# Order of the downward pieces at the seams, and order of the last element's closing steps

**Profile.** How to read it: one execution, slowest core, us unless ns; L and a number is a source line. 1 busy time by engine, 2 the same in 40 slices (tenths; PEclk the granted TensorE clock), 3 DMA queues, 4 the chain that set the end, 5 groups by cost and what they waited for, 6 DMA issues and landing times.

```text
span 524.9 us, 8231 instructions
## 1 busy us (share of the span) xinstructions
PE 481.7 (92%) x3134; PEld 350.7 (67%) x3143; DVE 361.4 (69%) x897; ACT 243.7 (46%) x401; POOL 84.3 (16%) x123
## 2 busy tenths in 40 slices
PE   7778698999999989999999989999999889989975
PEld 4533235888874457879864467879854477879865
DVE  5598446648975678758975578668955668544577
ACT  4383464441028766740037767630048728530364
POOL 6273322000002312000002222000003110000111
PEclk9979888999999999999999999999999989999999
DMA  2720501600000004110000004000000000000000
GB/s 84 208 102 3 150 3 27 131 14 2 1 5 0 1 14 108 31 32 10 1 5 0 1 26 106 22 20 2 1 4 1 1 1 2 0 21 1 1 1 20
DMA packets 15710, 15.26 MB, mean 29 GB/s; under 512 B 4257, under 2 KB 14312, under 8 KB 15384
## 3 DMA queue, kind: packets, MB, share of 16 engines
q1 hardware_dynamic: 15128, 11.86, 9.1%
q0 software_dynamic: 544, 2.88, 1.6%
HBM read 11.73 MB, written 2.82 MB: 28 GB/s over the span
## 4 chain that ended last, share of the span: by engine, by line
PE 63%; DVE 19%; ACT 9%; issue 4%; POOL 3%; DMA 2%; POOLq 0%; DVEq 0%
PE ps L1200 13%; PE ps L994 7%; PE ps L995 7%; PE ps L996 7%; DVE negmax L1587 6%; PE ps L1134 6%; PE ps L1108 5%; PE ps L1040 4%; ACT hidT L749 4%; PE ps L1292 2%; DMA hidT<-in_L_ffn_w 2%; PE ps L1266 2%; POOL ln_s L618 2%; PE ps L1036 2%; DVE hidT L1695 1%
## 5 line engine op out<-in xcount | busy, mean ns | idle before, releaser
L1587 DVE TENSOR_REDUCE negmax<-ps 128x2 f32<-128x768 f32 (+3 forms) x88 | 97.8, 1126 | 15.7 <-PE ps L1040 14.1
L749 ACT ACTIVATE hidT<-ps 128x1024 f32<-128x1024 f32 x80 | 79.2, 1028 | 52.4 <-PE ps L1108 52.2
L1200 PE MATMUL ps<-down,hidT 128*128 128x128 f32 x768 | 98.5, 276 | 1.6 <-DVE hidT L1695 1.6
L1200 PEld LDWEIGHTS ps<-down,hidT 128*128 128x128 f32 x768 | 94.8, 191 | 3.3 <-DVE hidT L1695 2.0
L1695 DVE TENSOR_TENSOR hidT<-silu,ps 128x512 f32<-128x512 f32 x88 | 59.4, 685 | 39.1 <-PE ps L996 32.1
L780 ACT ACTIVATE silu<-ps 128x512 f32<-128x512 f32 x88 | 52.3, 598 | 55.7 <-PE ps L996 55.6
L618 POOL TENSOR_TENSOR ln_s<-ln_s,power 128x1 f32<-128x1 f32 (+2 forms) x33 | 23.8, 722 | 326.6 <-DVE ln_s L1534 248.4
L994 PE MATMUL ps<-x_hi,up_hi 128*128 128x512 f32 x176 | 71.4, 406 | 2.0 <-DVE x_lo L1649 1.1
L995 PE MATMUL ps<-x_lo,up_hi 128*128 128x512 f32 x176 | 69.5, 395 | 0.0
L996 PE MATMUL ps<-x_hi,up_lo 128*128 128x512 f32 x176 | 69.3, 393 | 0.0
L1040 PE MATMUL ps<-kstack,q_rest 96*128 96x256 bf16 (+2 forms) x192 | 51.6, 336 | 0.0
(11 more groups left out here) (257 smaller groups left out, 721.1 us busy)
## 6 DMA issues: line engine op xcount, KB each, us to landing
q_rest<-q_scr SPq DMA_DIRECT2D x12, 288.0 KB
hidT<-in_L_ffn_w POOLq DMA_DIRECT2D x2, 1408.0 KB, 8.6
down<-in_L_ffn_w SPq DMA_DIRECT2D x4, 320.0 KB, 3.9
q_scr<-qparts SPq DMA_DIRECT2D x12, 96.0 KB, 2.1
xin<-in_L_attn_x SPq DMA_DIRECT2D x4, 256.0 KB, 3.5
q_head<-q_scr SPq DMA_DIRECT2D x9, 96.0 KB
kstack<-k_scr SPq DMA_DIRECT2D x27, 32.0 KB
out<-y SPq DMA_DIRECT2D x3, 256.0 KB, 2.3
```

The costliest lines, as they stand in the source:

```text
L749: sc.activation(probs[:, slot(n), :].rearrange("p (a n) -> p a n", a=2), ps[:, pair:pair + 2, :], ACT.Exp, scale=SCALE0).then_inc(act_exp, 1)
L1200: last = mm(ps[:, DOWN_BANKS[t], cols(e)], hidT[:, EXPERT_TILES[e][j], cols(t)], down[:, e * (FULL + 1) + j, :], start=(e == 0 and j == 0) ...
L1587: ve.tensor_reduce(negmax[:, qt, h0:h0 + 2 * hn].rearrange("p (a h) -> p a h", a=2), ps[:, pair:pair + 2, 0:hn * n].rearrange("p a (h n) - ...
```

**Timings so far.**

| what | us |
|---|---|
| median of 3 runs | 527.57 (524.19 to 529.27) |
| the profiled execution: its own time | 526.8 |
| the profiled execution: its span | 524.9 |
| TensorE (PE) busy | 481.7 (92%) |
| VectorE (DVE) busy | 361.4 (69%) |
| ScalarE (ACT) busy | 243.7 (46%) |
| mean granted clock of TensorE | 0.979 |

**Task.**

```python
x = layernorm(x + L0_attn(x))          # 4 x 512 x 128, 16 query heads of 8, causal
x = layernorm(x + L0_ffn(x))           # 4 usable experts of width 704, top 2 mixed
x = layernorm(x + L1_attn(x))          # one head, 64 wide queries, causal
x = layernorm(x + L1_ffn(x))
# L0_ffn: h = silu(x @ w1[e]) * (x @ w3[e]);  y[e] = h @ w2[e];  out = sum_e cw[e] * y[e]
# L1_ffn: h = x @ W1 + b1
#         q = h + (cos(th)*wr + sin(th)*wi) * wi * sin(th + 0.1*h) * 0.1
#         out = relu(q) @ W2 + b2
```

**Patch.** Of the first token tile's eight downward pieces, the four with the first halves of the hidden rows now come ahead of the four with the second halves; the first four wait for 19 hidden tiles, and the 22nd is waited for before the fifth piece. At a seam two pieces stand ahead of the first scores, and none stands behind groups 0, 11 and 21 (before: none behind group 21). In the last element, x3 of the first half is scaled, transposed and split before the scores of groups 1 and 2; the first two hidden matmuls come before the transposition of the probabilities, and that of group 2 before the values of group 1. ScalarE loads the table of sines behind the first half's hidden outputs. The last sums and statistics of VectorE are interleaved with the activations. The numbers of the clock-keeping matmuls change.

```diff
@@ -130,6 +130,7 @@
 N_TAIL = 46
 
 DOWN_PIECES = NT * E * 2
+DOWN_FIRST, DOWN_SKIP = 2, (0, 11, 21)
 DOWN_EARLY, DOWN_LATE = 21, 24
 LN_STAGES = 4
 X3_EARLY = 3
@@ -958,14 +959,14 @@
             sc.activation(x2T[:, half_cols(1)], ps[:, TAIL_BANKS[1][0], 0:2 * P], ACT.Copy).then_inc(act_x2T, 1)
             tail_qk1_out(1)
             tail_v1_out(1)
+            tail_x3_out(0)
             exp1(LAST, 1)
-            tail_x3_out(0)
             exp1(LAST, 2)
-            load_table(ACT.Sin, 0)
             for f in range(NF):
                 tail_hidden_out(0, f)
+            load_table(ACT.Sin, 0)
+            tail_sines(0, 0)
             tail_x3_out(1)
-            tail_sines(0, 0)
             tail_sines(0, 1)
             tail_hidden_out(1, 0)
             tail_sines(0, 2)
@@ -1192,8 +1193,13 @@
             def experts_down(b, n):
 
                 t, e, half = n // (2 * E), n // 2 % E, n % 2
+                if t == 0:
+
+                    e, half = n % E, n // E
                 if n == 0:
 
+                    pe.wait_ge(dve_hid, NM * b + OUT_AT + 2)
+                elif n == E:
                     pe.wait_ge(dve_hid, NM * (b + 1))
                 for j in ((0, 1, 2), (3, 4, 5))[half]:
 
@@ -1350,10 +1356,14 @@
                     first_tiles()
                     pe.wait_ge(w_out, 32)
                 else:
+                    pieces = iter(range(DOWN_EARLY))
+                    for _ in range(DOWN_FIRST):
+                        experts_down(prev, next(pieces))
                     for j in range(NG):
                         scores_for_max(b, j)
-                        if j < DOWN_EARLY:
-                            experts_down(prev, j)
+                        if j not in DOWN_SKIP:
+                            experts_down(prev, next(pieces))
+                    assert next(pieces, None) is None
                     for n in range(DOWN_EARLY, DOWN_PIECES):
                         if n == DOWN_LATE:
                             transpose_max(b)
@@ -1481,21 +1491,20 @@
             keep_clock(2, 1)
             tail_qk(1)
             tail_v(1)
-            keep_clock(4, 1)
+            tail_x3T(0)
+            keep_clock(2, 1)
             scores1(LAST, 1)
             scores1(LAST, 2)
-            tail_x3T(0)
-            keep_clock(2, 7)
-            transpose_p1(LAST, 1)
-            keep_clock(2, 7)
-            values1(LAST, 1)
-            transpose_p1(LAST, 2)
             tail_hidden(0, 0)
             tail_hidden(0, 1)
+            transpose_p1(LAST, 1)
+            keep_clock(1, 7)
+            transpose_p1(LAST, 2)
+            values1(LAST, 1)
+            tail_hidden(0, 2)
             values1(LAST, 2)
-            tail_hidden(0, 2)
             tail_hidden(0, 3)
-            keep_clock(3, 7)
+            keep_clock(7, 7)
             tail_x3T(1)
             keep_clock(4, 2)
             for f in range(NF):
@@ -2020,13 +2029,12 @@
                 ve.scalar_tensor_tensor(dst, half_angles(h)[:, f, :], th[:, 1, f:f + 1], dst,
                                         ALU.mult, ALU.add).then_inc(dve_act, 1)
 
-            def tail_sum(h):
+            def tail_add(h):
                 tiles = span(HALVES[h])
                 dve.wait_ge(pe_y, LAST + h + 1)
                 dve.wait_ge(pool_x3, LAST + h + 1)
                 tail.link(ve.tensor_tensor(res[:, tiles, :].rearrange("p t d -> p (t d)"), ps[:, TAIL_Y[h], 0:2 * P],
                                            x3[:, tiles, :].rearrange("p t d -> p (t d)"), ALU.add))
-                tail_stats(h, var_y)
 
             def tail_y(h):
                 dve.wait_ge(y_out, 16 * LAST + 1)
@@ -2047,12 +2055,12 @@
             tail_x2(1)
             dve.wait_ge(dve_r3, NB1 * LAST + 1)
             tail_stats(0, var_x3)
+            tail_x3(0)
             tail_qk_halves(1)
-            tail_x3(0)
+            tail_x3_lower(0)
             maximum1(LAST, 1)
             maximum1(LAST, 2)
             probs_out1(LAST, 1)
-            tail_x3_lower(0)
             probs_out1(LAST, 2)
             attend1(LAST, 1)
             attend1(LAST, 2)
@@ -2072,10 +2080,14 @@
             tail_activate(0, 3)
             tail_angle(1, 2)
             tail_angle(1, 3)
-            for f in range(NF):
-                tail_activate(1, f)
-            tail_sum(0)
-            tail_sum(1)
+            tail_activate(1, 0)
+            tail_activate(1, 1)
+            tail_add(0)
+            tail_activate(1, 2)
+            tail_activate(1, 3)
+            tail_stats(0, var_y)
+            tail_add(1)
+            tail_stats(1, var_y)
             tail_y(0)
             tail_y(1)
             tail.end()
```

**Outcome.**

| what | before | after |
|---|---|---|
| median, us | 526.89 (13 runs, 523.41 to 529.27) | 520.94 (13 runs, 517.83 to 523.97) |
| the profiled execution: its span | 524.9 | 519.2 |
| TensorE (PE) busy | 481.7 | 481.6 |
| VectorE (DVE) busy | 361.4 | 358.5 |
| mean granted clock of TensorE | 0.979 | 0.982 |

The account below looks back on a forecast made before the run. TensorE was taken as the limit at the seams, VectorE in the last tile and late closing chain. Gains of 2.3 (seams), 1.4 (behind the last element) and 0.2 (closing), 3.9 of 527.57, gave 523.7 us, range 520.5 to 526.7.

Parts of the forecast that it names:

- The seams, forecast 2.3 us in all: Hand-overs between elements, three times: filling TensorE's idle time and leaving pieces out gains 0.6 to 0.9 us each, about 2.3 together.
- three give about 2.3: The gain of 0.6 to 0.9 us read at one hand-over between elements, taken for all three: about 2.3 us.
- the piece left out behind group 11: At a hand-over between elements: omitting this downward piece frees another 0.2 to 0.4 us before VectorE sets the last tile's pace.
- 0.6 us behind group 0 with 0.1 of delay: At a hand-over: no piece between the first two groups brings next scores 0.6 us sooner; advanced pieces delay first scores perhaps 0.1.
- Behind the last element, forecast 1.4 us: Before the last downward matmuls: four of eight first pieces, needing 19 of 22 hidden tiles, fill TensorE's 1.6 us idle: 1.4 us.
- The closing part: Last element's closing chain: earlier probabilities shorten a VectorE wait, but VectorE is then full with angles; 0.2 us gained.
- Scaling x3 first: Closing chain: this 0.60 us step moves ahead of the split of queries and keys and delays it by about 0.4 us.
- Transposing the second probabilities ahead of the values: Closing chain: VectorE's 1.13 us of waiting for this transposition shrinks by about 0.6 us.
- Sooner sines: Closing chain: VectorE is full with angles in an unchanged order, so having these earlier brings nothing.
- The feared clock loss and stalled probabilities: Tail: TensorE's clock falls for some microseconds and queue order stalls probabilities, giving 530 us; slower by over 1% had chance 0.04.

**Why the prediction was right, and where its terms were off.**

The forecast was 523.7 us, within 1% of before as the likeliest; 520.94 us were measured, inside the range of 520.5 to 526.7 but near its lower edge, and the direction was right. The forecast gain was 3.9 us and the measured one 6.0. The ratio of 0.9884 lies a little beyond the 1% that was held likelier.

**The main cause.** TensorE no longer stands idle behind its last upward matmul at two of the three seams between elements (1.30 us ahead of the scores before) and behind the last element (1.58 us ahead of the downward matmuls), because the first pieces need only 19 of the 22 hidden tiles; and the pieces so advanced are missing later where TensorE was the limit. These are 4.2 us of the gain: 1.19 at each of the two seams and 1.85 behind the last element. With the new order of the pieces alone, without the new closing order, the kernel took 520.94 us against 526.98. With the early wait taken back (all 22 tiles) it took 527.32 us beside 528.98, and from the maxima's transposition at one seam to that at the next it took 116.45 us instead of 114.63. With the early wait kept but the pieces left out in the last tile, where VectorE takes eight maxima back to back, that distance was 115.73 us, against 115.82 before. So at a seam both conditions are needed; behind the last element the order by halves with the early wait is enough (with nothing moved at the seams the 1.85 us came in full).

**The seams, forecast 2.3 us in all, measured 2.5.** The sum came out by two errors against each other. The forecast gave each of the three seams 0.6 to 0.9 us. The second and third gave 1.19 each; the first gave 0.12 (29.40 to 29.28 us from the last upward matmul to the transposition of the maxima). Ahead of the first seam VectorE has no output of an earlier element to normalize, so the last hidden tiles came in time and TensorE already started its scores 0.46 us after the start of the last upward matmul: there was no hole to fill. Two pieces ahead of them delayed them by 1.32 us, and leaving out the two behind groups 0 and 11 gave 1.44 back. The step that failed is "three give about 2.3": the row was read at one seam and taken three times. The mis-sized term is the piece left out behind group 11, put at 0.2 to 0.4 us and worth 0.56. The other one, 0.6 us behind group 0 with 0.1 of delay, measured 0.62 net. That the sum fits so well is luck.

**Behind the last element, forecast 1.4 us, measured 1.85** from the start of the last upward matmul to the first mix of the last tile. The mechanism, first pieces filling the page's 1.6 us of idle time, was right and the hole mis-sized. The idle time of 1.58 us is counted from the end of the last upward matmul, 0.39 us after its start. But matmuls in a row start 0.23 us apart: after the change the first piece starts at 462.56, behind an upward matmul that started at 462.33. From start to start the distance fell from 1.97 to 0.23 us, which is 1.74; another 0.1 came within the pieces. The Trainium skill says in "TensorE: Matmul & The Clock Gate", Part 2 ("What happens when you issue a matmul"), that the drain of one matmul overlaps the fill of the next; this trace agrees, with starts 0.23 us apart against a printed duration of 0.39 us, whose end the profile models.

**The closing part, from the first mix of the last tile to the end: forecast 0.2 us, measured 0.82.** Scaling x3 first was put at 0.4 us of delay and cost 0.2: the queries of the second half are split 6.26 us after the first mix instead of 6.05, since the scaling and the wait ahead of it (0.81 us) stand where VectorE waited 1.24 us before. Transposing the second probabilities ahead of the values was put at 0.6 us and gave 1.03: with that exchange alone taken back the closing part took 33.87 us instead of 32.83. The forecast had taken this from VectorE's wait of 1.13 us; but in the kernel before a step of 0.41 us, the split of x3, stood just ahead of that wait, and the change moves it away. Without the exchange the wait is then 1.46 us, and with it 0.45. That is the term of this part that was mis-sized. Sooner sines brought nothing, as forecast: scaling the second half's x3 lies 5.70 us sooner in the trace after (502.12 instead of 507.82), and the last scaling of y 5.69 (516.37 instead of 522.06), so nothing was won between them. The interleaved sums moved the first half's sum ahead by another 1.5 us, and nothing that ends the kernel came sooner by it.

**What is left.** 5.2 us of the 6.0 are placed. The two spans also differ by 0.6 us ahead of the first seam, in unchanged code, where the eight profiles differ by up to 4.7 us among themselves. The profile with the shortest front part also has the highest granted clock over its first 115 us, 0.97 against 0.90 to 0.96 in the others. The two kernels with the old order of the pieces have the longest front parts; whether that is chance no run shows. The rest of the 6.0 us is within the interval of 4.8 to 7.4.

**The feared clock loss and stalled probabilities**, put at 530 us, did not come: the granted clock is 1.00 from 491 to 523 us before and from 486 to 517 us after, and the copy of the second transposed probabilities comes 11.48 us after the first mix instead of 12.29.

**What to carry to other kernels.**

An idle hole in front of a hand-over can be filled with work that needs only the earlier tiles, if the consumer's wait is split to match; but then take that work out of a later stretch where the same engine is the limit, or the hole only moves. Measure a hole from start to start of the pipelined instructions, not from the printed end, and look at every repetition of it before multiplying. To judge parts of a few microseconds, compare distances between marks inside the profiles rather than spans.

**What the runs showed of the hardware.**

The clock of TensorE fell to its lower level (1.2 of 2.4 GHz, 0.5 of full) for 3.4 us in the last element, 41 to 42 us behind the third transposition of the maxima, in five of the eight profiles and not in three. The busy time by stretch for the kernel after and for the kernel with the downward pieces alone, which have the same code up to that point, in stretches at the same distance from the third transposition (stretch, length, busy us and instruction count of PE, PEld, DVE, ACT, POOL, then the granted clock, DMA share and GB/s):

```profile
414.20:418.20 4.00, 1.49 (x10) 1.06 (x10) 3.44 (x14) 2.20 (x4) 1.09 (x2) 1.00 0.00 0
418.20:422.20 4.00, 3.73 (x20) 3.73 (x21) 1.39 (x7) 0.90 (x2) 0.00 (x0) 0.57 0.00 0
```

```profile
414.53:418.53 4.00, 1.50 (x10) 1.07 (x10) 3.43 (x14) 2.21 (x4) 1.09 (x2) 1.00 0.00 0
418.53:422.53 4.00, 3.71 (x31) 3.52 (x32) 2.37 (x11) 0.95 (x2) 0.54 (x1) 1.00 0.00 0
```

In both TensorE did the same work in the four microseconds before (10 matmul records, 1.49 and 1.50 us busy); in the first the clock then fell, to 0.57 on the mean of the stretch, in the second it stayed at 1.00. What decides between the two, no run shows. The Trainium skill states, in "TensorE: Matmul & The Clock Gate", Part 1, that the clock is set by how busy TensorE has been recently; the fall behind the mostly idle stretch agrees, and that it can also stay away behind the same work is what these rows add. The price is seen in the distance from the third transposition of the maxima to the last upward matmul: 85.7 to 85.9 us in the five profiles with the fall, 84.5 in the three without. That is 1.2 us, as much as one seam gained, and it separates the spans of kernels that do not differ there; it is why the variant with the transposition put back shows a span of 519.0 us, below the 519.2 of the kernel after, though its closing part is 1.03 us longer.
